# An embedding of 257 columns read twice, a transform table held twice, and gathers indexed straight from the token tile

## The edit

- The embedding table has 257 columns: the last of the 256 columns, and then all 256. The matmul gives 257 columns. VectorE reads its output as two overlapping runs of 256 columns, starting at columns 0 and 1, in one multiplication with the sines and cosines (now in this order).
- The transform table is the 64 columns held twice, side by side. Each transform matmul gives 128 columns, of which ScalarE reads the first 64.
- The gathers take their indices from a column of the token tile; the index copies, their semaphore and a semaphore increment on GpSimd go. Eight semaphores are used in turn. In the embedding stage the loop over gathers is written out.

```diff
-        dft = sb("dft", [P, MC])
+        dft = sb("dft", [P, P])
-        w_embed = sb("w_embed", [FEAT + 1, 2 * D])
-        phase_cs = sb("phase_cs", [P, 2 * D])
+        w_embed = sb("w_embed", [FEAT + 1, D + 1])
+        phase_sc = sb("phase_sc", [P, 2, D])
...
-        def gather(pool, i, slot):
-            s = slot % 2
-            after(pool, gathered[s], (i - s) * 8)
-            nc.gpsimd.tensor_copy(idx[s][:, :], tokens[:, bass.ds(i, 1)]).then_inc(idx_ready, 1)
-            pool.wait_ge(idx_ready, i + 1)
+        def gather(pool, i):
+            after(pool, gathered[i % GATHERS], (i // GATHERS) * 16)
             after(pool, feats_turned, i - RING + 1)
-            hold(pool, passed_pool)
-            nc.gpsimd.indirect_dma_start(out=feats[slot][:, :], out_offset=None, in_=a["table"],
-                                         in_offset=bass.IndirectOffsetOnAxis(ap=idx[s][:, :], axis=0)
-                                         ).then_inc(gathered[s], 16)
+            nc.gpsimd.indirect_dma_start(out=feats[i % RING][:, :], out_offset=None, in_=a["table"],
+                                         in_offset=bass.IndirectOffsetOnAxis(ap=tokens[:, i:i + 1], axis=0)
+                                         ).then_inc(gathered[i % GATHERS], 16)
...
-                step(v.tensor_copy(w_embed[:, D + 1:2 * D], w_embed[:, 0:D - 1]))
-                step(v.tensor_copy(w_embed[:, D:D + 1], w_embed[:, D - 1:D]))
+                step(v.tensor_copy(w_embed[:, 0:1], w_embed[:, D:D + 1]))
...
-                with pool.Fori(1, B // RING) as r:
-                    for slot in range(RING):
-                        gather(pool, r * RING + slot, slot)
+                for i in range(RING, B):
+                    gather(pool, i)
...
-                    nc.scalar.copy(spectrum[:, :, :, bass.ds(i, 1)].rearrange("p h m b -> p (h m) b"),
-                                   ps_dft[s][:, 0:HALVES * MC].rearrange("p (m b) -> p m b", b=1)).then_inc(spec_written, 1)
+                    nc.scalar.copy(spectrum[:, :, :, bass.ds(i, 1)].rearrange("p h m b -> p h (m b)"),
+                                   ps_dft[s][:, 0:HALVES * P].rearrange("p (h m) -> p h m", h=HALVES)[:, :, 0:MC]).then_inc(spec_written, 1)
...
-                    nc.tensor.matmul(ps_emb[s][:, :], feats_t[s][:, :], w_embed[:, :], start=True, stop=True).then_inc(embedded, 1)
+                    nc.tensor.matmul(ps_emb[s][:, 0:D + 1], feats_t[s][:, :], w_embed[:, :], start=True, stop=True).then_inc(embedded, 1)
...
-                        last = nc.tensor.matmul(ps_dft[s][:, h * MC:(h + 1) * MC], emb[s][:, h * P:(h + 1) * P], dft[:, :],
+                        last = nc.tensor.matmul(ps_dft[s][:, h * P:(h + 1) * P], emb[s][:, h * P:(h + 1) * P], dft[:, :],
...
-                    nc.vector.tensor_tensor(rotated[s][:, :], ps_emb[s][:, :], phase_cs[:, :], ALU.mult).then_inc(phase_applied, 1)
+                    rolled = ps_emb[s][:, 0:D]
+                    both = bass.AP(rolled.tensor, rolled.offset, [list(rolled.ap[0]), [1, 2], [1, D]])
+                    nc.vector.tensor_tensor(rotated[s][:, :, :], both, phase_sc[:, :, :], ALU.mult).then_inc(phase_applied, 1)
...
-                    nc.vector.tensor_tensor(emb[s][:, :], rotated[s][:, 0:D], rotated[s][:, D:2 * D], ALU.add).then_inc(emb_ready, 1)
+                    nc.vector.tensor_tensor(emb[s][:, :], rotated[s][:, 1, :], rotated[s][:, 0, :], ALU.add).then_inc(emb_ready, 1)
...
-        "dft": dft.astype(np.float32),
+        "dft": np.concatenate([dft, dft], axis=1).astype(np.float32),
```

More of the change, by code:

```diff
@@ L155, in tower @@
         tokens = fb("tokens", [P, B], I32)
-        idx = [fb(f"idx{s}", [P, 1], I32) for s in range(2)]
-        tokens_loaded, idx_ready = sem("tokens_loaded"), sem("idx_ready")
-        gathered = [sem(f"gathered{s}") for s in range(2)]
+        tokens_loaded = sem("tokens_loaded")
+        GATHERS = 8
+        gathered = [sem(f"gathered{s}") for s in range(GATHERS)]
         feats_turned = sem("feats_turned")
-        def gather(pool, i, slot):
-            s = slot % 2
-            after(pool, gathered[s], (i - s) * 8)
-            nc.gpsimd.tensor_copy(idx[s][:, :], tokens[:, bass.ds(i, 1)]).then_inc(idx_ready, 1)
-            pool.wait_ge(idx_ready, i + 1)
+        def gather(pool, i):
+            after(pool, gathered[i % GATHERS], (i // GATHERS) * 16)
             after(pool, feats_turned, i - RING + 1)
-            hold(pool, passed_pool)
-            nc.gpsimd.indirect_dma_start(out=feats[slot][:, :], out_offset=None, in_=a["table"],
-                                         in_offset=bass.IndirectOffsetOnAxis(ap=idx[s][:, :], axis=0)
-                                         ).then_inc(gathered[s], 16)
+            nc.gpsimd.indirect_dma_start(out=feats[i % RING][:, :], out_offset=None, in_=a["table"],
+                                         in_offset=bass.IndirectOffsetOnAxis(ap=tokens[:, i:i + 1], axis=0)
+                                         ).then_inc(gathered[i % GATHERS], 16)
         with ExitStack() as ph:
@@ L226, in _ @@
                 sp.dma_start(pos[:, :], a["pos_phases"][0:T, :]).then_inc(loaded_embed, 16)
-                sp.dma_start(w_embed[FEAT:FEAT + 1, 0:D], a["fte_b"].rearrange("(o d) -> o d", o=1)).then_inc(loaded_tables, 16)
+                sp.dma_start(w_embed[FEAT:FEAT + 1, 1:D + 1], a["fte_b"].rearrange("(o d) -> o d", o=1)).then_inc(loaded_tables, 16)
                 sp.dma_start(ident[:, :], c["ident"]).then_inc(loaded_tables, 16)
@@ L266, in _ @@
                 act.wait_ge(setup_chain, 21)
-                nc.scalar.activation(phase_cs[:, D:2 * D], reduced[:, :], ACT.Sin)
-                nc.scalar.activation(phase_cs[:, 0:D], folded[:, :], ACT.Sin).then_inc(act_chain, 1)
+                nc.scalar.activation(phase_sc[:, 0, :], reduced[:, :], ACT.Sin)
+                nc.scalar.activation(phase_sc[:, 1, :], folded[:, :], ACT.Sin).then_inc(act_chain, 1)
                 act.wait_ge(loaded_weights, 16 * WEIGHTS)
@@ L280, in _ @@
                 for i in range(RING):
-                    gather(pool, i, i)
+                    gather(pool, i)
             def tile_jobs():
@@ L344, in _ @@
                 step(v.tensor_scalar(feat_re[:, :], feat_re[:, :], small[:, 14:15], None, ALU.mult))
-                step(v.scalar_tensor_tensor(out=w_embed[0:FEAT, 0:D], in0=feat_im[:, :], scalar=small[:, 15:16],
+                step(v.scalar_tensor_tensor(out=w_embed[0:FEAT, 1:D + 1], in0=feat_im[:, :], scalar=small[:, 15:16],
                                             in1=feat_re[:, :], op0=ALU.mult, op1=ALU.add))
                 dve.wait_ge(loaded_tables, 16 * TABLES)
-                step(v.tensor_copy(w_embed[:, D + 1:2 * D], w_embed[:, 0:D - 1]))
-                step(v.tensor_copy(w_embed[:, D:D + 1], w_embed[:, D - 1:D]))
+                step(v.tensor_copy(w_embed[:, 0:1], w_embed[:, D:D + 1]))
                 def quantise(x2, n):
@@ L391, in tower @@
             feats_t = [tb(f"feats_t{s}", [FEAT + 1, P]) for s in range(2)]
-            rotated = [tb(f"rotated{s}", [P, 2 * D]) for s in range(2)]
+            rotated = [tb(f"rotated{s}", [P, 2, D]) for s in range(2)]
             emb = [tb(f"emb{s}", [P, D]) for s in range(2)]
@@ L447, in turn_feats @@
                     s = n % 2
-                    pe.wait_ge(gathered[s], (i - s) * 8 + 16)
+                    pe.wait_ge(gathered[n % GATHERS], (i - n % GATHERS) * (16 // GATHERS) + 16)
                     after(pe, feats_t_ready, i - 1)
```

## What the kernel has to compute

```python
real = freq_real_w[tokens]                      # rows of a table, 32 + 32 numbers a token
imag = freq_imag_w[tokens]
w = softplus(mode_weights)
real = real * w
imag = imag * w
c, s = cos(phase_offset), sin(phase_offset)
real_rot = real * c - imag * s
imag_rot = real * s + imag * c
x = concatenate([real_rot, imag_rot], axis=-1) @ fte_w + fte_b      # 64 -> 256
x = x * cos(pp) + roll(x, 1, axis=-1) * sin(pp)                     # pp: position phases, 128 x 256
residual = x
...
x_ft = rfft(xb, axis=2, norm='ortho')           # along the 128 tokens; 32 modes are used
```

## Where the time went without the edit

| what | us |
|---|---|
| time, median of 3 (lowest to highest) | 4580.62 (4579.75 to 4581.84) |
| the profiled execution: its time, its span | 4580.04, 4578.3 |
| TensorE busy over the span | 4153.1 (91%) |
| embedding matmul, L458, 256 records: busy, mean of one | 245.3, 1.062 |
| rotation, VectorE, L476, 128 records: busy, mean of one | 88.5, 0.691 |
| first MATMUL record of the embedding stage, last ScalarE record of it | starts at 95.8, starts at 438.8 |

### One profiled run, no edit

The page is one execution under the profiler, slowest core; times in us unless marked ns, Lnnn a source line. Parts: engine busy times, 40 slices in busy tenths (PEclk is TensorE's granted clock), DMA queues, the critical chain, the costliest instruction groups (busy, mean ns, idle before and its releaser), DMA issues. The chain is left out here.

```text
span 4578.3 us, 78805 instructions
## 1 busy us (share of the span) xinstructions
PE 4153.1 (91%) x21924; PEld 2847.3 (62%) x21924; DVE 2922.0 (64%) x6361; ACT 1757.8 (38%) x3345; POOL 1726.6 (38%) x2014
## 2 busy tenths in 40 slices
PE   2998799899989968999999999999988999999999
PEld 1665665566556646666666666666665666666666
DVE  4443422222222227777777777777777999999998
ACT  0222112221222115555555555555554444444444
POOL 5440144443444343333333333333333443444343
PEclk8555899999999989999999999999999999999999
DMA  2221100100010000010000000000001111111111
GB/s 76 62 62 51 28 28 28 37 27 27 27 37 27 23 20 28 28 31 28 29 29 29 30 27 31 27 31 27 31 26 40 46 46 45 45 46 47 45 45 41
DMA packets 190668, 164.74 MB, mean 36 GB/s; under 512 B 36241, under 2 KB 187794, under 8 KB 190610
## 3 DMA queue, kind: packets, MB, share of 16 engines
q1 hardware_dynamic: 181138, 153.83, 10.9%
q0 software_dynamic: 4096, 4.20, 0.5%
q10 hardware_dynamic: 5376, 5.97, 0.4%
HBM read 96.82 MB, written 67.11 MB: 36 GB/s over the span
## 5 line engine op out<-in xcount | busy, mean ns | idle before, releaser
L1347 PE MATMUL ps_gu<-w_gu,ff_xqt 128*128 128x352 f32 x2048 | 641.4, 466 | 0.9 <-ACT ff_xqt L1306 0.9
L1347 PEld LDWEIGHTS ps_gu<-w_gu,ff_xqt 128*128 128x128 f32 x2048 | 380.4, 191 | 203.8 <-issue 3.0
L918 POOL TENSOR_SCALAR_AFFINE_SELECT at_probs<-at_probs 128x2048 f32<-128x2048 f32 x128 | 256.6, 2005 | 625.8 <-ACT at_probs L987 625.8
L762 DVE TENSOR_TENSOR x<-ps_y,xb 128x1024 f32<-128x1024 f32 x32 | 39.2, 1225 | 687.7 <-PE ps_y L722 687.7
L722 PE MATMUL ps_y<-w,hid 128*128 128x256 f32 x2048 | 474.8, 395 | 0.8 <-ACT hid L672 0.8
L1003 PE MATMUL ps_tr<-ident,at_stack 128*128 128x128 f32 x3072 | 433.6, 277 | 35.6 <-ACT at_qt L931 31.9
L705 PE MATMUL ps_h<-x1t,w 128*128 128x512 f32 x1024 | 449.3, 597 | 0.0
L722 PEld LDWEIGHTS ps_y<-w,hid 128*128 128x128 f32 x2048 | 407.7, 201 | 61.2 <-ACT hid L672 1.6
L1003 PEld LDWEIGHTS ps_tr<-ident,at_stack 128*128 128x128 f32 x3072 | 342.9, 141 | 106.2 <-ACT at_qt L931 55.2
L1373 PE MATMUL ps_dn<-w_dn,ff_hqt 128*128 128x256 f32 (+1 forms) x1536 | 379.2, 389 | 1.9 <-ACT ff_hqt L1330 1.9
L1144 DVE TENSOR_REDUCE at_neg_max<-ps_s 128x8 f32<-128x1024 f32 x256 | 313.4, 1224 | 104.8 <-PE ps_s L1060 103.4
(11 more groups left out here) (203 smaller groups left out, 8124.0 us busy)
## 6 DMA issues: line engine op xcount, KB each, us to landing
residual<-emb SPq DMA_DIRECT2D x128, 128.0 KB, 1.7
res_in<-residual SPq DMA_DIRECT2D x32, 512.0 KB, 4.3
mixed<-h_out SPq DMA_DIRECT2D x32, 512.0 KB, 3.2
at_h_in<-mixed SPq DMA_DIRECT2D x128, 128.0 KB, 2.0
at_h_again<-mixed SPq DMA_DIRECT2D x128, 128.0 KB, 2.2
attended<-at_h_new SPq DMA_DIRECT2D x128, 128.0 KB, 2.0
ff_h_in<-attended SPq DMA_DIRECT2D x128, 128.0 KB, 2.0
ff_h_again<-attended SPq DMA_DIRECT2D x128, 128.0 KB, 2.1
```

The costliest lines, as they stand in the source:

```text
L918: nc.gpsimd.affine_select(out=probs[s][:, :, :], in_=probs[s][:, :, :], compare_op=ALU.is_ge, fill=0.0, base=0, pattern=[[0, N_HEAD], [1, ...
L1347: last = nc.tensor.matmul(ps_gu[:, n, 0:HALF], xqt[s][:, k, :], w_gu[:, k, n * HALF:(n + 1) * HALF], start=(k == 0), stop=(k == HALVES - 1))
```

## Forecast, written ahead of the run

The prediction took GpSimd's gathers to end the setup and TensorE at clock 0.50 to bound the embedding stage. At full clock the stage saves 160 us, with the setup 178, giving about 4405 us, range 4375 to 4475.

## On the chip

Run time went down by 4.0%.

The changed kernel takes 4397.24 us (median of 4 runs, 4396.23 to 4399.25) against 4581.23 us measured beside it for the kernel before: a ratio of 0.9599, 95% interval 0.9583 to 0.9616, so 184 us faster. The forecast was 4405 us, with a range of 4375 to 4475 us.

The account below looks back on a forecast made before the run.

Parts of the forecast that it names:

- The setup ends 17 to 19 us earlier: Setup: without index copies and the wait two gathers back, GpSimd finishes near 75 us, transposes end last, saving 17 to 19 us.
- halving the embedding saves 0.85 us a step: Embedding stage at clock 0.50: 257 columns take 0.86 us against 1.71; 95 to 105 us saved, kernel about 4465 us.
- The doubled transform costs little: Embedding stage, TensorE: four transform matmuls fill 0.95 us with 64 columns; 128 columns at the same rate need 0.85.
- The clock goes to full: Embedding stage: half-filled matmuls fall from two thirds of TensorE's work to under half, clock goes to full; chance 0.55.
- The stage of 180 us: Embedding stage at full clock: GpSimd's 96 remaining gathers at 1.78 us, some 175 us, give about 180 instead of 343.
- step of 1.2 us for VectorE: Embedding stage at full clock: VectorE needs 0.69 and 0.43 us plus gaps, 1.2 us a step; TensorE about 1 us.
- The way to slower: Embedding stage: denser VectorE slows 96 gathers to 4.2 us each, 403 us, kernel 4623 us; slower had chance 0.02.

## Afterwards

### Why the prediction was right, and where a term was off

The main cause of the 184 us: in the embedding stage TensorE's step was the bound, 2.66 us at half clock, and the change both halves its largest part and brings the clock from 0.50 to 1.00, so that a step takes 1.34 us. The doubled transform table is what brings the clock up: added alone to the kernel before it took 4454.4 us, 127 us less, with more work for TensorE; taken alone out of the changed kernel it left 4452.2 us, 55 us more, with the clock at 0.50 throughout. The parts add up in order: new gathers alone 4557.6 us (24.0 less than before), with the shorter embedding 4452.2 (105.4 less), with the doubled table 4397.2 (55.0 less). Out of that order each has another worth, since they share one limit: with the doubled table straight behind the gathers the kernel took 4426.5 us, 131.2 less, and the shorter embedding then gave 29.2.

- **The setup ends 17 to 19 us earlier: right in what ends it, a little small in size.** The next stage starts 20.2 us earlier (95.8 to 75.6). GpSimd no longer ends the setup, and its last work ends 17.4 us earlier (92.1 to 74.7); the stage's first transpose follows that after 0.9 us instead of 3.7, which fits the 2.5 us (median) that a gather's rows take to land. The forecast let GpSimd finish near 75 us, and it finished at 52.4: without the index copy, a gather follows the one before after 0.30 us of idle time and not 0.81, so 1.25 us each where VectorE doesn't hold it up.
- **At half clock, halving the embedding saves 0.85 us a step, 95 to 105 us: right.** With the shorter embedding and the transform over 64 columns the step was 1.82 us at a granted clock of 0.50, against 2.66 before, and the shorter embedding on top of the new gathers was worth 105.4 us.
- **The doubled transform costs little: right.** The forecast read 0.95 us for the four transform matmuls with 64 columns from their busy time, which overlaps the next instruction. From their start to the start of the next instruction it is 0.75 us at half clock (203.17 to 203.92 us with the transform over 64 columns again), and with 128 columns 81.64 - 80.79 = 0.85 us, in one of the few steps of the changed kernel before its clock rose:

```profile
80.79 1.06 PE L457 MATMUL ps_dft<-dft,emb 128*128 128x128 f32 x4
...
81.64 0.42 PE L443 MATMUL ps_ft<-ident,feats 128*64 128x128 f32 x1
```

  So 64 columns more cost 0.1 us, not the 0.43 us that they would cost at the embedding's 1.67 ns a column and pass. Each of the four matmuls has its own weight load; that the loads set the pace with 64 columns fits, but was not isolated.
- **The clock goes to full, at a chance of 0.55: right, and by the doubled table, but the reason given does not hold.** The halved embedding and the early start, the two other candidates, leave it at 0.50 when the table is narrow (4452.2 and 4557.6 us). The forecast's reason was that matmuls with only 65 of 128 rows, the embedding's, fall from two thirds of TensorE's work to under half. That share does not tell the kernels apart. With the shorter embedding and the narrow table it is 0.86 of 1.82 us, under half, and the clock stays at 0.50. With 512 columns and the doubled table it is 1.70 of 2.77 us, close to the 1.71 of 2.66 before, and the clock rises. So that share pointed the right way by luck. What in the added columns the chip responds to was not tried and stays open. The Trainium skill, page "TensorE: Matmul & The Clock Gate", section "What's actually happening", says that the throttled state is the default and that activity releases it. The trace agrees only in part: before the change TensorE's records leave no gap in 332 us, and the granted clock stayed at 0.50.
- **The stage of 180 us: right in size (180.8 measured), wrong in what sets it.** The forecast let GpSimd set the length, at about 1.78 us for each of the 96 remaining gathers, some 175 us, and this step failed. It took the 0.81 us between index copy and gather for part of the gather; without the copy it is 0.30 us, and GpSimd needs 1.25 us a gather, or 1.34 where it follows the other engines. The forecast's step of 1.2 us for VectorE was too short: VectorE works 2.22 us in two steps, as forecast, but also waits 0.38 us for the embedding matmul, while TensorE waits 0.37 us for VectorE's sum. 128 steps of 1.34 us are 172 us. The first 7 us at half clock and five waits of VectorE for the store of an earlier result, 5.0 us together, make up most of the rest. Two errors of opposite sign left the sum where it was, which is luck.
- **The gathers matter beyond the setup, where alone the forecast counted a saving for them.** With the old gathers put back into the changed kernel, it took 4448.7 us, 51.5 more, 19 of them in the setup. A gather with its index copy comes every 2.12 us on average, where TensorE's step is 1.34; so GpSimd sets the stage, 210.1 us instead of 180.8. TensorE then waits for rows, and the clock falls to as low as 0.50. Whether that fall costs time of its own is not shown, since a step at half clock, 1.93 us, is still shorter than a gather.
- **The way to slower, all 96 gathers at 4.2 us under a busier VectorE: did not come.** In the embedding stage the gathers take 0.94 us throughout. Only in the setup do some take longer, up to 4.62 us, beside VectorE's long instructions that quantise the weights.

### What to carry to other kernels

Where TensorE is busy without a gap and yet its granted clock stands at 0.50, look at what it is busy with: wider matmuls whose extra columns nobody reads can raise the clock, and here they cost 0.1 us of a 1.9 us step and gave back 55 us. Price such a change at both clocks, and then find the next limit at the upper one: it decides how much of the gain stays, and a feeder that is too slow (a gather every 2.12 us against a step of 1.34) takes part of it back. An idle time charged to a predecessor (0.81 us behind an index copy) is not a fixed part of the instruction: it can go with the predecessor.

### What the runs showed of the hardware that was not expected

- A short wait on TensorE can be followed by a fall of its clock. Near 149 us of the changed kernel VectorE waited 1.86 us for a store of an earlier result, TensorE 2.10 us for VectorE, and the clock fell. The length of the wait alone does not tell the cases apart: 1.76 us near 110 us left the clock at 1.00, and with the doubled table alone 1.33 us came before the fall near 189 us. The kernel before, where TensorE is the bound, has no wait for a store between 100 and 432 us. The timeline of the changed kernel:

```profile
111.39 0.71 PE L457 MATMUL ps_dft<-dft,emb 128*128 128x128 f32 x4 [1.76 <-DVE emb L474]
...
150.56 0.42 DVE L474 TENSOR_TENSOR emb<-rotated 128x256 f32<-128x256 f32 x1 [1.86 <-DMA residual<-emb]
...
151.04 1.17 PE L457 MATMUL ps_dft<-dft,emb 128*128 128x128 f32 x4 [2.10 <-DVE emb L474]
...
152.00 0.42 PE L443 MATMUL ps_ft<-ident,feats 128*64 128x128 f32 x1
152.22 1.06 PE L450 MATMUL ps_emb<-w_embed,feats_t 65*128 65x257 f32 x2
```

  The embedding's two passes take 1.06 us there and 0.60 at full clock; the clock was back some 3 us later.
- An indirect gather with its index in the token tile was issued every 1.25 us, with 0.30 us idle before each; behind an index copy the idle time was 0.81 to 0.89 us. Which part of the copy or its semaphore makes the difference was not isolated.
- Gathers beside VectorE's long tensor-tensor instructions of the setup take longer: the one at 49.28 us took 3.09 us beside two such instructions of 3.36 us, and the one at 38.46 us took 4.62 us beside one and a tensor-scalar instruction of 1.76 us behind it, against 0.94. The Trainium skill, page "GPSIMD Engine Reference", section "Specifications", says that GpSimd shares its interfaces to SBUF (the on-chip memory that holds the tiles) with VectorE and contends with VectorE's instructions with two SBUF inputs. The setup agrees: beside VectorE's reduction of 3.35 us at 32.45 us, with one input, the gathers took 0.94 to 0.95 us. But in the embedding stage, where VectorE's sum has two such inputs but takes only 0.42 us, the gathers stay at 0.94 us.
- The setup's own work ended 2.1 us later than before (74.7 against 72.6 us): the earlier gathers share the first 30 us with the weight loads, and VectorE's quantising began at 32.5 us, not 30.7. That the loads were slowed by the gathers was not tested.
